# Reordering the keys' stage, and its last slabs, in a fused eight-core decoder

**Trace summary.** How to read it: one execution, slowest core, us unless ns; L and a number is a source line. 1 busy time by engine, 2 the same in 40 slices (tenths; PEclk the granted TensorE clock), 3 DMA queues, 4 the chain that set the end, 5 groups by cost and what they waited for, 6 DMA issues and landing times.

```text
span 647.3 us, 11703 instructions; the slowest of 8 cores (637.8 to 647.3 us)
## 1 busy us (share of the span) xinstructions
PE 588.9 (91%) x4343; PEld 317.0 (49%) x4343; DVE 426.9 (66%) x736; ACT 394.9 (61%) x696; POOL 261.6 (40%) x252
## 2 busy tenths in 40 slices
PE   5987999999999898999999999948899999998897
PEld 2564545464565344444444444423455555555443
DVE  1367555141214349889888888869899999998542
ACT  3235342752543265777777777631899999998731
POOL 2000010000150003445445445535798998899500
PEclk9999897999999699999999999969999999999999
DMA  7963450009921211445455355296344443448103
GB/s 208 281 169 71 115 147 0 2 27 260 216 56 47 83 48 48 143 162 175 140 170 179 126 181 176 87 209 180 97 120 121 120 119 102 121 117 316 53 0 102
DMA packets 51049, 82.51 MB, mean 127 GB/s; under 512 B 5950, under 2 KB 37823, under 8 KB 50994
## 3 DMA queue, kind: packets, MB, share of 16 engines
q1 hardware_dynamic: 50994, 81.77, 44.0%
HBM read 63.27 MB, written 18.49 MB: 126 GB/s over the span
## 4 chain that ended last, share of the span: by engine, by line
PE 43%; DVE 23%; issue 21%; DMA 5%; ACT 4%; POOL 4%; SPq 0%; POOLq 0%; ACTq 0%; DVEq 0%
PE banks L1372 10%; PE banks L1698 10%; PE banks L1730 5%; DVE k_whole L1538 5%; DVE k_scale L1533 4%; DVE x_largest L1852 3%; DVE x_r8T L1866 2%; PE banks L1741 2%; PE banks L623 2%; DVE k_rest L1548 2%; PE banks L628 2%; PE banks L1382 2%; DMA w_down<-in_f_w_down 2%; DVE k_inv L1535 2%; PE banks L637 2%
## 5 line engine op out<-in xcount | busy, mean ns | idle before, releaser
L1372 PE MATMUL banks<-k_wkv,k_ctx 128*125 128x512 f32 x384 | 170.4, 593 | 1.3 <-ACT banks L1435 1.3
L1810 ACT ACTIVATE x_steps<-banks,x_bias,q_pair_scale 112x1000 uint16<-112x1000 f32 x96 | 113.6, 1183 | 27.0 <-DVE x_bias L1859 18.0
L1852 DVE TENSOR_REDUCE x_largest<-banks 112x1 f32<-112x500 f32 x192 | 122.3, 675 | 9.7 <-PE banks L1698 8.6
L1698 PE MATMUL banks<-x_kS,q_qS 96*112 96x500 bf16 x384 | 111.4, 386 | 10.1 <-DMA x_kS<-k_parts 6.6
L1372 PEld LDWEIGHTS banks<-k_wkv,k_ctx 128*125 128x125 f32 x384 | 69.6, 188 | 78.7 <-issue 77.5
L1514 POOL TENSOR_TENSOR k_k<-k_scale,k_whole 125x1536 f32<-125x1536 f32 x16 | 44.9, 2807 | 104.4 <-DVE k_whole L1543 95.4
L1844 POOL TENSOR_SCALAR values<-x_v_steps 125x256 f16<-125x256 f32 x72 | 77.7, 1079 | 6.3
L1839 POOL TENSOR_TENSOR x_v_steps<-values,k_row 125x256 f32<-125x256 f32 x96 | 68.4, 723 | 15.3 <-DVE values L1877 15.3
L1508 POOL TENSOR_TENSOR k_part<-k_rest,k_part 128x750 bf16<-128x750 f32 x32 | 50.1, 1567 | 55.8 <-ACT k_part L1454 55.8
L1698 PEld LDWEIGHTS banks<-x_kS,q_qS 96*112 96x112 bf16 x384 | 42.3, 130 | 37.7 <-DVE x_largest L1852 12.5
L1730 PE MATMUL banks<-ident,x_steps 112*128 112x112 bf16 x768 | 53.3, 212 | 7.8 <-DVE x_r8T L1866 4.6
(11 more groups left out here) (288 smaller groups left out, 871.0 us busy)
## 6 DMA issues: line engine op xcount, KB each, us to landing
x_kS<-k_parts SPq DMA_DIRECT2D x48, 375.0 KB, 3.7
k_parts<-k_part SPq DMA_DIRECT2D x47, 375.0 KB, 3.6
k_ctx<-in_all_ctxT SPq DMA_DIRECT2D x16, 750.0 KB, 5.6
w_in<-in_f_w_in SPq DMA_DIRECT2D x20, 384.0 KB
w_down<-in_f_w_down SPq DMA_DIRECT2D x20, 192.0 KB
w_in<-in_f_w_in SPq DMA_DIRECT2D x10, 352.0 KB
w_in<-in_f_w_in SPq DMA_DIRECT2D x6, 512.0 KB
w_down<-in_f_w_down SPq DMA_DIRECT2D x10, 176.0 KB
```

Of the source, the lines that this page charges most:

```text
L1372: last = nc.tensor.matmul(self.kv_ps[t // 2 % self.PAIR_RING][:, t % 2, :], self.ctx[s % self.CTX_RING][:, c, j * KP:(j + 1) * KP], self.w ...
L1698: return self.P.nc.tensor.matmul(bank, self.queries.qS[:, g // self.NC, :], slot[:, at:at + KC], start=True, stop=True)
L1810: nc.scalar.activation(self.steps[g % 2][:, 0:self.CHUNK].rearrange("p (k n) -> p k n", k=2), self.score_ps[g % 2], ACT.Exp, bias=self.bia ...
L1852: nc.vector.tensor_reduce(self.largest[:, p % 2, 2 * c + k:2 * c + k + 1], self.first_bank(g, k), X_AXIS, ALU.max).then_inc(self.max_done, 1)
```

**Timings so far.**

| what | value |
|---|---|
| time, median of 3 runs | 650.09 us |
| the profiled execution's own time | 649.04 us |
| its span on the slowest core (core 1) | 647.3 us, mean granted clock 0.974 |
| TensorE busy | 588.9 us (91%) |
| VectorE busy | 426.9 us (66%) |
| ScalarE busy | 394.9 us (61%) |
| GpSimd busy | 261.6 us (40%) |
| shortest and longest core span | 637.8 and 647.3 us |
| period of a slab in the loop | 12.0 us |
| last keys taken out of PSUM, start | 416.94 us |
| bias of the first pair of heads, start | 454.92 us |

**Reference program.**

```python
q = (x @ Wq + bq) / 4                  # 16 heads of 16, rounded per row and head as k is
kv = (cond @ Wkv + bkv)                # 12,000 context rows, keys and values
k = round(k / s) * s                   # s = max|k| / 127, one per row and head
v = round(v / s) * s                   # s = max|v| / 127 over all rows, one per column
attn = softmax(q @ k.T)
attn = round(attn / s) * s             # s = max(attn) / 255, one per query
out = attn @ v @ Wp + bp
```

**Change tried.** In the loop VectorE computes the remainder of the first half between the whole steps and their cast. SyncE stores each slab one turn later, in two portions around the load of the next context slab. Behind the loop VectorE casts the last slab too, GpSimd multiplies it in two halves, and the order of the last parts changes on each engine. The last slab's three parts lie in buffers of the experts' weights. Slot 5 (keys 10,000 to 12,000 of the first pair of heads) is filled with the stored keys up to 10,500 from DRAM and with the parts of the last two slabs straight from SBUF. The bias is one instruction instead of two.

```diff
-            spare = whole[:].rearrange("p n d -> p (n d)")[:, 464:464 + 2 * self.WIDTH].bitcast(BF16)
+        self.last_parts = [P.weights.early[x][0].rearrange(...)[:, 0:2 * self.WIDTH].bitcast(BF16)... for x in range(3)]
...
 def sync(self, sp, x3):
-        for s in range(self.SLABS):
+        for s in range(self.SLABS + 1):
+            before = s - self.LAG - 1
+            if before >= 0:
+                store(before, (0,))
             if s >= 1 and s + self.CTX_RING - 1 < self.SLABS:
                 load(s + self.CTX_RING - 1)
-            if s >= self.LAG:
-                store(s - self.LAG)
+            if s == self.SLABS:
+                x3.sync_first(sp, range(x3.IN_CTX))
+            if before >= 0:
+                store(before, (1, 2))
         s = self.SLABS - 1
-        x3.sync_first(sp, range(x3.IN_CTX))
-        store(s - 1, (0, 1))
-        x3.sync_first(sp, range(x3.IN_CTX, x3.FIRST_SLOTS))
+        x3.sync_first(sp, range(x3.IN_CTX, x3.IN_CTX + 1))
+        store(s - 1, (0,))
+        x3.sync_first(sp, range(x3.IN_CTX + 1, x3.FIRST_SLOTS))
+        x3.load_stored(sp, self.ROWS * (s - 1))
+        store(s - 1, (1,))
+        for x in range(3):
+            x3.load_part(sp, s - 1, x)
         store(s - 1, (2,))
-        store(s, (0,))
+        x3.load_part(sp, s, 0)
+        x3.load_part(sp, s, 1)
         sp.wait_ge(self.turn_done, 2 * self.SLABS)
         x3.load(sp, x3.NEXT_SLOT)
-        store(s, (1, 2))
+        x3.load_part(sp, s, 2)
+        store(s)
...
 def tensor(self, pe, x3):
         turn(s - 1, 1)
+        turn(s, 0)
         pe.wait_ge(self.queries.qS_ready, 1)
         for g in range(2):
             for k in range(2):
                 x3.first(pe, g, k)
-        turn(s, 0)
         P.keep_busy(2, 5)
+        turn(s, 1)
...
-        turn(s, 1)
...
 def scalar(self, act):
         first_part(s - 1, 0)
+        first_part(s - 1, 1)
         second_part(s - 1, 0)
-        first_part(s - 1, 1)
-        act.wait_ge(self.last_steps, 1)
-        nc.scalar.activation(self.steps[s % 2], self.whole[s % 2][:], ACT.Copy).then_inc(self.last_steps, 1)
         second_part(s - 1, 1)
         first_part(s, 0)
+        second_part(s, 0)
+        first_part(s, 1)
+        second_part(s, 1)
...
 def gpsimd(self, pool):
+        for h in range(2):
+            half = [t[:, :, h * 128:(h + 1) * 128]... for t in (self.k[s % self.K_RING], self.steps[s % 2])]
+            nc.gpsimd.tensor_tensor(half[0], scale[...], half[1], ALU.mult).then_inc(self.khat_done, 1)
+            last_part(s - 1, h)
+        for h in range(2):
+            last_part(s, h)
...
 def steps(s):
             whole = nc.vector.tensor_tensor(...)
-            if s == self.SLABS - 1:
-                whole.then_inc(self.last_steps, 1)
+            if 1 <= s < self.SLABS - 1:
+                P.dve_steps += 1
+                whole.then_inc(P.dve_step, 1)
+                rest(s - 1, 0)
+                dve.wait_ge(P.dve_step, P.dve_steps)
             else:
                 link(whole)
-                nc.vector.tensor_copy(self.steps[s % 2], self.whole[s % 2][:]).then_inc(self.steps_done, 1)
+            nc.vector.tensor_copy(self.steps[s % 2], self.whole[s % 2]).then_inc(self.steps_done, 1)
...
 def vector(self, dve, x3):
-        scales(s)
-        rest(s - 1, 0)
+        scales(s, lambda: rest(s - 1, 0))
         steps(s)
         rest(s - 1, 1)
-        largest(s)
+        largest(s, lambda: rest(s, 0))
         nc.vector.tensor_copy(self.row[:, 0:1], self.vmax[:, 0:1]).then_inc(self.vmax_turned, 1)
         x3.maxima(dve, 0)
+        rest(s, 1)
...
-        rest(s, 0)
         x3.maxima(dve, 1)
-        rest(s, 1)
...
+    def load_stored(self, sp, end):
+        u = self.FIRST_SLOTS
+        start = u * self.SLOT * self.CHUNK
+        sp.dma_start(self.kS[u][:, 0:end - start], self.keys.kT_dram[0:2 * HD, :, start:end].rearrange("d x t -> (d x) t")).then_inc(self.k_loaded[u], 16)
+
+    def load_part(self, sp, s, x):
+        keys, u = self.keys, self.FIRST_SLOTS
+        sp.wait_ge((keys.part0_done, keys.part1_done, keys.part2_done)[x], 2 * s + 1)
+        at = s * keys.ROWS - u * self.SLOT * self.CHUNK
+        sp.dma_start(self.kS[u][x::3, at:at + keys.ROWS], keys.parts(x, s)[0:2 * HD, 0].rearrange("p a n -> p (a n)")).then_inc(self.parts_loaded, 16)
...
 def maxima(self, dve, g):
-            link(nc.vector.tensor_tensor(self.m[:], self.m[:], self.queries.pair_scale[:, p:p + 1], ALU.mult))
             wait(dve, self.exp_done, self.NC * (p - 1))
-            nc.vector.tensor_scalar(self.bias[:, p % 2:p % 2 + 1], self.m[:], math.log(255.0), None, ALU.add).then_inc(self.bias_ready, 1)
+            nc.vector.tensor_scalar(self.bias[:, p % 2:p % 2 + 1], self.m[:], self.queries.pair_scale[:, p:p + 1], math.log(255.0), ALU.mult, ALU.add)\
+                .then_inc(self.bias_ready, 1)
```

More of the change, by code:

```diff
@@ L1288, in __init__ @@
         self.part1_done, self.part2_done, self.stored = sem("part1_done"), sem("part2_done"), [sem(f"stored{x}") for x in range(3)]
-        self.last_steps = sem("last_steps")
         self.vmax_turned, self.diag_done, self.row_done, self.row_ready = sem("vmax_turned"), sem("diag_done"), sem("row_done"), sem("row_ready")
@@ L1304, in allocate @@
         for r in (1, 2, 0):
-            whole = s.sb(f"k{r}", [128, self.TILES, D])
-            self.k[r] = whole[0:KP]
-            if r == 2:
-                spare = whole[:].rearrange("p n d -> p (n d)")[:, 464:464 + 2 * self.WIDTH].bitcast(BF16)
-                self.last_part0 = spare.rearrange("p (h a n) -> p h a n", h=2, a=2)
-        self.whole = [s.sb(f"whole{r}", [KP, self.TILES, D], I16) for r in range(2)]
-        self.steps = [w[:].bitcast(BF16) for w in self.whole]
+            self.k[r] = s.sb(f"k{r}", [KP, self.TILES, D])[:]
+        self.whole = [s.sb(f"whole{r}", [KP, self.TILES, D], I16)[:] for r in range(2)]
+        self.last_parts = [P.weights.early[x][0].rearrange("p t c n -> p (t c n)")[:, 0:2 * self.WIDTH].bitcast(BF16).rearrange("p (h a n) -> p h a n", h=2, a=2)
+                           for x in range(3)]
+        self.steps = [w.bitcast(BF16) for w in self.whole]
         self.scale, self.inv = ([s.sb(f"{n}{r}", [KP, self.TILES * H]) for r in range(2)] for n in ("scale", "inv"))
@@ L1376, in turn @@
         def turn(s, h):
-            if h == 0:
-                pe.wait_ge(self.khat_done, s + 1)
+            if h == 0 or s == self.SLABS - 1:
+                pe.wait_ge(self.khat_done, s + h + 1)
             wait(pe, self.part0_done, 2 * s + h)
@@ L1452, in second_part @@
             act.wait_ge(self.rest_done, 2 * s + h + 1)
-            wait(act, self.stored[1], 16 * s)
-            nc.scalar.activation(self.part[1][:, h], self.rest[h][:], ACT.Copy).then_inc(self.part1_done, 1)
+            if s < self.SLABS - 1:
+                wait(act, self.stored[1], 16 * s)
+            nc.scalar.activation(self.parts(1, s)[:, h], self.rest[h][:], ACT.Copy).then_inc(self.part1_done, 1)
         act.wait_ge(self.loaded, 32)
@@ L1484, in scalar @@
         last.then_inc(self.diag_done, 1)
-        first_part(s, 1)
-        second_part(s, 0)
         act.wait_ge(self.row_done, 1)
         nc.scalar.activation(self.row[:], self.vscale_ps[0:KP, 256:256 + D], ACT.Copy).then_inc(self.row_ready, 1)
-        second_part(s, 1)
     def parts(self, x, s):
-        return self.last_part0 if x == 0 and s == self.SLABS - 1 else self.part[x][:]
+        return self.last_parts[x] if s == self.SLABS - 1 else self.part[x][:]
     def heads(self, t):
@@ L1502, in gpsimd, with last_part @@
         P, nc = self.P, self.P.nc
-        def last_part(s):
-            for h in range(2):
-                pool.wait_ge(self.part1_done, 2 * s + h + 1)
+        def last_part(s, h):
+            pool.wait_ge(self.part1_done, 2 * s + h + 1)
+            if s < self.SLABS - 1:
                 wait(pool, self.stored[2], 16 * s)
[L1508 to L1513, removed]
+            nc.gpsimd.tensor_tensor(self.parts(2, s)[:, h], self.rest[h][:], self.parts(1, s)[:, h], ALU.subtract).then_inc(self.part2_done, 1)
+        for s in range(self.SLABS - 1):
+            pool.wait_ge(self.steps_done, s + 1)
             nc.gpsimd.tensor_tensor(self.heads(self.k[s % self.K_RING]), self.wide(self.scale[s % 2]), self.heads(self.steps[s % 2]), ALU.mult)\
@@ L1516, in gpsimd, with largest, scales @@
             if s + 1 >= self.LAG:
-                last_part(s + 1 - self.LAG)
-        for s in range(self.SLABS + 1 - self.LAG, self.SLABS):
-            last_part(s)
+                for h in range(2):
+                    last_part(s + 1 - self.LAG, h)
+        s = self.SLABS - 1
+        pool.wait_ge(self.steps_done, s + 1)
+        scale = self.scale[s % 2][:].rearrange("p (n h) -> p n h", n=self.TILES)
+        for h in range(2):
+            half = [t[:, :, h * 128:(h + 1) * 128].rearrange("p n (h e) -> p n h e", e=HD) for t in (self.k[s % self.K_RING], self.steps[s % 2])]
```

(29 more changed lines are left out.)

**After the run.** Faster: a run takes 1.4% less time than it did.

The kernel after takes 640.42 us, the median of 4 runs (637.8 to 667.39), against 649.41 us for the kernel before, the median of 4 runs (648.0 to 705.92). Each has one run far above its others, which is left out of the ratio as disturbed. That ratio is 0.9864, with a 95% interval of 0.983 to 0.9897: 8.8 us faster, give or take 2 (649.41 x 0.0136). The profiled execution of after took 639.28 us (649.04 before), its slowest core 637.5 us (647.3), and the mean of its eight cores' spans is 632.7 us (642.9).

A forecast was written before the change was run, and what follows sets the result against it. TensorE was taken as nearly full in the keys' loop, its only gap waiting for the remainder; behind it, ScalarE's store wait delayed slab 15. 5 + 4.5 + 0.7 = 10.2 us, from 650.1 to 640.0 us; range 635 to 646 us.

The forecast's parts named there:

- The remainder ahead of the cast: Keys' loop: the turn can go about 0.48 us earlier, TensorE using only its gap, 0.33 us a slab; 5 us over 14 slabs.
- a rounding up for the weight load: Keys' loop: 0.33 us gap a slab over 14 slabs, counted as 5 us with the weight load included.
- The context loads between the stores: Keys' loop: counted at nothing, since TensorE's gap ends on the remainder and not on a load.
- The tail behind the loop: Behind the loop: slab 15's dequantization starts near 425 instead of 429.48, turns and maxima 4 to 5 us earlier; 4.5 us taken.
- the floor of the maxima: Behind the loop: VectorE's 24 maxima, 0.59 us each, 14 us, stay, so no more than 4 to 5 us comes off.
- The one-step bias: Drops a 0.36 us step at the first pair of heads, less at the seven others, where the pipeline hides part; 0.7 us.
- everything later only shifts with these stages: Scores and experts' weights start on semaphores of these stages and shift with them; no separate size given.
- The way in which it could have gone slower: Loads and stores collide, ScalarE waits every slab, tail keeps its length; 0.3 us a slab, 655 us. Over 2% slower: chance 0.03.

**Why the prediction was right in its sum, and wrong in its terms.**

The time was forecast at 640.0 us and measured at 640.42, and the change was forecast at 10.2 us and measured at 8.8 (6.7 to 11 by the interval). The direction, the size and the place of the largest part were right; but the loop (first to last projection) brought 7.5 us in the mean of the cores where 5 were counted, and the tail (last projection to first bias) 1.9 where 4.5 were, and these errors cancelled. That the time came within 0.5 us of the forecast is luck. **The main cause of the 8.8 us is the keys' loop: it fell from 192.3 us on four cores and 195.1 to 195.7 us on the other four to 186.4 or 186.5 us on all eight, and with its two edits alone one execution took 641.93 us.** The two edits are VectorE's remainder of the first half ahead of the cast, and SyncE's context load ahead of the stores of parts 1 and 2. The cores' mean spans give them 9.5 us against the kernel before (642.9 to 633.4), 1.2 of which lie ahead of the first projection, where nothing was changed; among cores at full clock in runs made side by side they give 6.0 (639.5 to 633.5).

**The remainder ahead of the cast, counted at 5 us: right, 5.9 us.** The reading was that TensorE is full but for one gap a slab, behind the remainder, so a 0.48 us earlier remainder buys no more than the gap. The slab fell from 12.0 to 11.6 us. With this edit alone, four of six cores at full clock took 186.4 us. On one of them TensorE then was busy for 185.18 us, so no more than 1.2 us is to be had there from the other engines. The gap itself gave less than the 5.9 us: on core 1 TensorE's idle time in the loop fell by 3.4 us (192.3 less 187.68, and 186.4 less 185.17) and its busy time by 2.5. The forecast had a rounding up for the weight load in it; which instructions the 2.5 us belong to the profile doesn't show.

**The context loads between the stores, counted at nothing: this is the step that failed.** It was argued from the gap of the slowest core, core 1, where TensorE waits for no load. On cores 4 to 7 it waited 3.7 to 4.3 us for loads. SyncE issued each load behind stores that wait for parts 1 and 2, and there the loads also took longer to land (a median of 7.3 to 7.5 us, against 5.3 to 5.6 on cores 0 to 3). With the remainder alone moved, two cores kept 1.3 and 3.8 us of these waits and took 188.8 and 191.5 us; with the loads moved too, all eight took 186.4 or 186.5 and had no such wait. After the change the load goes out at 370.80 us on core 1, just as ScalarE takes the slab's last keys; before it, on the same core, at 397.86 where ScalarE took them at 392.94, 5 us later. The landing became shorter too (4.3 to 5.6 us), and which of the two ended the waits the runs don't separate. Cores 4 to 7 gained 3 us more than the others, which is 1.6 us in the mean of the cores. Not all of it need be the loads': with the remainder alone, two of these four cores were already at 186.4, and what the six cores at full clock still lacked was 1.25 us in their mean. The loads moved alone were run too, but only at a lowered clock (199.0 to 208.8 us in the loop), so what they bring by themselves is not shown. How much of this reaches the metric depends on which core is the slowest.

**The tail behind the loop, counted at 4.5 us: mis-sized, 1.9 us (means of 38.4 and 36.5).** The cast on VectorE did bring the dequantization's first half from 13.2 to 7.9 us behind the last projection on core 1, as forecast. But core 1 was again no fair sample: its 6.8 us of ScalarE's waiting for a store was the longest of the eight (0 to 6.8, mean 3.3), and in the mean of the cores the dequantization stood 10.5 us behind the last projection before, and its halves 7.8 and 14.0 us behind it after. Two things kept the gain small.
- The stores of slab 13 still land late. The scale of the values now stands behind slab 15's first remainder, that behind GpSimd's part 2 of slab 14, and that behind the waits of ScalarE and GpSimd for these stores. The piece from the last projection to the inverse of the values' scale grew from a mean of 17.2 to 19.3 us. It is 17.5 us where ScalarE waited 3.3 us for the store and 21.5 where it waited 7.0. About half of the growth came with the new order of loads and stores: with the loop's two edits alone, by which three loads of slots come ahead of two of slab 13's stores, the piece took 18.2 us and ScalarE waited 5.4 to 6.3 us on every core, where with the remainder alone it took 16.6.
- The maxima that follow shrank from 21.2 to 17.2 us, since slot 5 no longer keeps TensorE waiting (1.5 to 4.9 us before, by core; on core 4 it had no work at all from 443.6 to 447.6 us) and both remainders of slab 15, 0.94 us each, moved out of the piece. They could have been 15.8. On core 1 TensorE waited 3.94 us for the first half's dequantization and 3.08 us for the second's (it was busy for 3.68 of the 8 us from 412.9 on), and behind each wait the granted clock fell to 0.50, that is 1.2 GHz, the second time until about 431.8 us. A score's matmul then takes 0.62 us instead of 0.37, and so do the idle matmuls laid between the scores: two scores started 1.06 us apart in the mean from 427.39 to 431.61 us, more than the 0.68 of a maximum there, and TensorE paced VectorE. With more matmuls laid into the waits for the dequantization, four cores kept 1.00 (2.4 GHz) and took 15.8 or 15.9 us. This is a gain not made rather than a new cost: the mean clock of the piece was much the same before (0.92) and after (0.90). The Trainium skill, "TensorE: Matmul & The Clock Gate", section "What's actually happening", says that the gate sets the clock by how busy the array has recently been; this trace agrees, with 0.50 on core 1 from 424.9 to 428.9 us, behind the waits, and 1.00 again from 432.9 on, when TensorE was busy throughout.

The forecast read the floor of the maxima rightly from 0.59 us each, but as if the clock were given.

**The one-step bias, counted at 0.7 us: not seen.** The 0.36 us step is gone from the first pair. From the first to the last bias it is 138.6 us with the new bias and 138.7 us in the kernel that changed the loop alone: 0.1 us, less than the 2 us by which single cores differ. Of the 18.0 us that ScalarE waited for the bias in the page of before, 14.6 were for the first one. The seven others had 3.4 us, and 2.5 after, so little was there to win.

**That everything later only shifts with these stages: nearly.** The stretch behind the last bias was 1.0 us longer in the mean after (54.6 and 55.6); in the loop-only kernel it was 54.8. The runs don't tell whether that is the change or chance.

**The way in which it could have gone slower** was stores and loads in each other's way in every slab, at 0.3 us a slab. In the loop it didn't happen: the median landing of the context loads fell on core 1 from 5.6 to 4.8 us, and TensorE gained no new wait. Behind the loop the two did meet once, at slab 13's stores.

On the slowest core alone the account would mislead: core 1 was it both times and gained 9.8 us, but 5.5 of them came before the first projection, where nothing was changed (starts range from 213.5 to 224.0 us without pattern), 5.9 in the loop, 0.3 in the tail, and it lost 1.9 behind it.

**What to carry to other kernels.**

Before a moved transfer is counted at nothing, read the waits of a core on each die: the slowest core's page is one sample, and a load that just lands in time there can be 4 us of waits on four others. In a loop where one engine is full but for a gap, the gap gives the gain's size roughly: here its rows gave 5 us where 5.9 were measured, 3.4 of them as idle time. Behind the loop, a chain of short dependent steps is not priced by its steps, nor by the core on which its wait is longest. A forecast of it has to ask what still waits for a store, and what the clock will be after TensorE's waits.

**What the runs showed of the hardware that was not expected.**

The granted clock has a third value in these runs, 0.81, held for 100 us and more in the loop, though TensorE was never idle. Core 0 of an execution of the kernel before with only the remainder moved ahead of the cast, as a window:

```profile
300.00:400.00 100.00, 100.00 (x256) 47.22 (x255) 73.13 (x66) 63.84 (x93) 41.48 (x21) 0.81 0.60 136
```

It came to pairs of cores, not to dies: in the six executions of this kernel the cores with a mean clock under 0.95 were 20 of 48, always as cores 0 and 1, 2 and 3, 4 and 5, or 6 and 7. Mean clocks and spans of the profiled execution:

```profile
core 0: 664.6 us, clock 0.937
core 1: 662.7 us, clock 0.934
core 2: 637.2 us, clock 0.979
core 3: 631.9 us, clock 0.983
```

A loop that keeps TensorE full feels such a clock in full, and the gap that this change closes is then not there: in an earlier execution of the same kernel, with a clock of 0.89, TensorE was busy for 199.96 of 200 us on core 0.
